# Order of expert weight loads, form of the router logits and place of three row weights in a one-core attention, expert and scan kernel

### What does this kernel compute?

```python
x = L0_attn_a_hidden_states                       # (8, 512, 256) float32
x = x + attention(_layernorm(x))
x = x + _L0_ffn_ref(_layernorm(x), ...)           # first experts
x = x + scan_block(_layernorm(x))                 # a state space scan
x = x + _L0_ffn_ref(_layernorm(x), ...)           # second experts

def _L0_ffn_ref(inputs, router_w, w1, w3, w2):    # E = 8 experts, K = 2
    logits = x @ router_w                         # 256 -> 8
    top_vals, top_idx = jax.lax.top_k(logits, K)
    importance = softmax(top_vals)
    one_hot = top_idx[..., None] == jnp.arange(E)[None, None, :]
    combine = jnp.sum(jnp.where(one_hot, importance[..., None], 0.0), axis=1)
    gate = jax.nn.silu(jnp.einsum('th,ehf->etf', x, w1))
    up = jnp.einsum('th,ehf->etf', x, w3)
    expert_out = jnp.einsum('etf,efh->eth', gate * up, w2)
    return jnp.einsum('te,eth->th', combine, expert_out)
```

### What was edited?

The weights of the second expert stage are loaded in the order 5, 6, 7, 0, 1, 2, 3, 4, and the table of tiles numbers the experts by that order. The router logits of the second experts are computed with the expert on the partition (8 x 512), copied by ScalarE and turned; the turns of the tokens stand one slot earlier for it. GpSimd finds the row weights of the second experts' first three tiles in the slot in which the first of them begins, and no longer six steps later. VectorE waits for the last tile inside the scan stage before it writes the tables again.

```diff
+LOADED_FIRST = 5
...
     def read_tables(self, dve, bank, loaded_first=0):
...
+        if loaded_first:
+            then(nc.vector.tensor_scalar(self.tsum[:, :], wide[:, 0, :], float(loaded_first - E), -float(E), ALU.is_ge, ALU.mult))
+            then(nc.vector.tensor_tensor(self.tsum[:, :], self.tsum[:, :], wide[:, 0, :], ALU.add))
+            then(nc.vector.tensor_scalar(self.tile_expert[:, :], self.tsum[:, :], float(2 * E - loaded_first), None, ALU.add))
+        else:
+            then(nc.vector.tensor_scalar(self.tile_expert[:, :], wide[:, 0, :], float(E), None, ALU.add))
...
+    def logits_by_expert(self, pe, r):
+        pe.wait_ge(self.xT_ready, HC * (r + 1))
+        for c in range(HC):
+            last = self.nc.tensor.matmul(self.logit_bank[0:E, :], self.router[:, c, :], self.xT[:, c, :], start=c == 0, stop=c == HC - 1)
+        last.then_inc(self.by_expert, 1)
+    def logits_out(self, act, r):
+        act.wait_ge(self.by_expert, r + 1)
+        self.nc.scalar.copy(self.lgT[:, :], self.logit_bank[0:E, :]).then_inc(self.lgT_ready, 1)
+    def turn_logits(self, pe, r):
+        pe.wait_ge(self.lgT_ready, r + 1)
+        for i in range(QT):
+            last = self.nc.tensor.transpose(self.logit_bank[:, i * E:(i + 1) * E], self.lgT[:, i * P:(i + 1) * P], self.ident[0:E, 0:E])
+        last.then_inc(self.routed, 1)
...
-                    sp.dma_start(w[:, e], w_dram[e].rearrange("(c p) f -> p c f", p=P)).then_inc(w_in, 16)
+                    sp.dma_start(w[:, e], w_dram[(e + loaded_first) % E].rearrange("(c p) f -> p c f", p=P)).then_inc(w_in, 16)
...
-                    i = tile_at(tile_step(b, n), 6)
-                    if i is not None:
-                        if i == LATE:
-                            for k in range(NY - 1):
-                                known(LATE + k)
-                        add_rows(i)
+                    if tile_step(b, n) == begins(LATE):
+                        for k in range(NY - 1):
+                            known(LATE + k)
+                    if tile_at(tile_step(b, n), 6) is not None:
+                        add_rows(tile_at(tile_step(b, n), 6))
...
-                        if n in (13, 14):
-                            way2.turned_out(act, b - 1, (n - 13,))
+                        if n in (12, 13):
+                            way2.turned_out(act, b - 1, (n - 12,))
                         if n == 15:
+                            way2.logits_out(act, b - 1)
                             way2.ratios(act, b - 1)
...
             dve.wait_ge(t_known, INSIDE)
+            dve.wait_ge(t_out, INSIDE)
             way2.find_tiles(dve, len(FULL_AT))
-            way2.read_tables(dve, pp)
+            way2.read_tables(dve, pp, LOADED_FIRST)
...
-                    if b >= 1 and n in (10, 11):
-                        if n == 10:
+                    if b >= 1 and n in (9, 10):
+                        if n == 9:
...
+                    if b >= 1 and n == 12:
+                        way2.logits_by_expert(pe, b - 1)
                     if b >= 1 and n == 13:
-                        way2.logits(pe, b - 1)
+                        way2.turn_logits(pe, b - 1)
...
-            way2.logits(pe, B - 1)
+            way2.logits_by_expert(pe, B - 1)
+            way2.turn_logits(pe, B - 1)
```

More of the change, by code:

```diff
@@ L833, in begin @@
         self.lg = sb("lg", [P, QT, E])
+        self.lgT = sb("lgT", [E, S]) if full_first else None
         self.top = [sb(f"top{c}", [P, QT]) for c in range(2)]
@@ L859, in begin @@
         self.xT_ready = sem("xT_ready")
+        self.by_expert = sem("by_expert")
+        self.lgT_ready = sem("lgT_ready")
         self.routed = sem("routed")
@@ L1065, in find_tiles, with read_tables @@
                                 ALU.mult).then_inc(self.cells_ready, 1)
-    def read_tables(self, dve, bank):
+    def read_tables(self, dve, bank, loaded_first=0):
         nc = self.nc
@@ L1076, in read_tables @@
         wide = bank[:, 288:288 + 2 * MTILES].rearrange("p (k t) -> p k t", k=2)
-        then(nc.vector.tensor_scalar(self.tile_expert[:, :], wide[:, 0, :], float(E), None, ALU.add))
+        if loaded_first:
[4 more added lines that the diff above has]
+            then(nc.vector.tensor_scalar(self.tile_expert[:, :], wide[:, 0, :], float(E), None, ALU.add))
         then(nc.vector.tensor_copy(self.tile_expert_f[:, :], wide[:, 0, :]))
@@ L1166, in finish_sp, with build_experts @@
         sp.wait_ge(self.pads_in, 16 * E)
-def build_experts(nc, sems, tag, cf, weights, weights_in, w_in, xs, total, tile_expert, tile_row, is_expert, stored, clear, load_next, n_tiles):
+def build_experts(nc, sems, tag, cf, weights, weights_in, w_in, xs, total, tile_expert, tile_row, is_expert, stored, clear, load_next, n_tiles, loaded_first):
     ident = cf[:, CF_ID:CF_ID + P]
@@ L1935, in _ @@
             way2.turned_out(act, B - 1)
+            way2.logits_out(act, B - 1)
             way2.ratios(act, B - 1)
@@ L2217, in states @@
                                 pe.wait_ge(way2.placed, b - 1)
-                        way2.turn(pe, b - 1, 1 - par, (n - 10,))
+                        way2.turn(pe, b - 1, 1 - par, (n - 9,))
+                    if b >= 1 and n == 12:
+                        way2.logits_by_expert(pe, b - 1)
                     if b >= 1 and n == 13:
-                        way2.logits(pe, b - 1)
+                        way2.turn_logits(pe, b - 1)
                     spread_c(b, par, n + 1)
@@ L2247, in _, with build_ffn @@
             way2.turn(pe, B - 1, (B - 1) % 2)
-            way2.logits(pe, B - 1)
+            way2.logits_by_expert(pe, B - 1)
+            way2.turn_logits(pe, B - 1)
             way2.count(pe, B - 1)
             way2.widen_tables(pe, pp, 2)
-def build_ffn(nc, sems, tag, cf, weights_in, xs, total, way, stored, clear=(), load_next=None, first=0, n_tiles=MTILES):
+def build_ffn(nc, sems, tag, cf, weights_in, xs, total, way, stored, clear=(), load_next=None, first=0, n_tiles=MTILES, loaded_first=0):
     with ExitStack() as ctx:
@@ L2264, in build_ffn @@
         build_experts(nc, sems, tag, cf, (w1, w3, w2), weights_in[1:], w_in, xs, total, way.tile_expert[:, first:], way.tile_row[:, first:],
-                      way.is_expert[:, first:, :], stored, clear, load_next, n_tiles)
+                      way.is_expert[:, first:, :], stored, clear, load_next, n_tiles, loaded_first)
 def build_layers(nc, hidden, cf_in, cb_in, attention_in, mamba_in, ffn_in, out):
@@ L2339, in build_layers @@
             keep3.close()
-            build_ffn(nc, sems, "f2", cf, ffn_in, xs2, out_rows, way2, pool_dmas[1][1], first=AHEAD_OF_TWO, n_tiles=MTILES - AHEAD_OF_TWO)
+            build_ffn(nc, sems, "f2", cf, ffn_in, xs2, out_rows, way2, pool_dmas[1][1], first=AHEAD_OF_TWO, n_tiles=MTILES - AHEAD_OF_TWO,
+                      loaded_first=LOADED_FIRST)
 def _tables(np, bf16):
```

### What did one profiled run look like?

How to read it: one execution, slowest core, us unless ns; L and a number is a source line. 1 busy time by engine, 2 the same in 40 slices (tenths; PEclk the granted TensorE clock), 3 DMA queues, 4 the chain that set the end, 5 groups by cost and what they waited for, 6 DMA issues and landing times. The chain is left out here.

```text
span 2406.3 us, 28737 instructions
## 1 busy us (share of the span) xinstructions
PE 1943.0 (81%) x8486; PEld 1090.7 (45%) x8487; DVE 1277.0 (53%) x2369; ACT 1030.4 (43%) x1821; POOL 746.3 (31%) x949
## 2 busy tenths in 40 slices
PE   2777887888888399689997979796779793299998
PEld 1344444444454256344454444454345452166665
DVE  4645555554562322206877777777767794022222
ACT  1143334334434122266775757574557471022222
POOL 0002011111111124233635545454325553044443
PEclk9689989989999699899999999998889896699999
DMA  4804134044040273455553635351245452622221
GB/s 138 158 2 106 35 75 100 32 83 93 15 106 29 67 244 51 113 164 161 156 152 117 175 113 168 117 165 53 88 139 164 122 156 71 221 47 42 45 44 24
DMA packets 173547, 249.64 MB, mean 104 GB/s; under 512 B 17872, under 2 KB 120592, under 8 KB 170256
## 3 DMA queue, kind: packets, MB, share of 16 engines
q1 hardware_dynamic: 142896, 203.64, 29.7%
q0 software_dynamic: 30528, 44.49, 9.4%
HBM read 188.21 MB, written 61.55 MB: 104 GB/s over the span
## 5 line engine op out<-in xcount | busy, mean ns | idle before, releaser
L1982 DVE TENSOR_TENSOR_SCAN ma_hs<-ma_dA,ma_dBx 128x1024 f32<-128x1024 f32 x128 | 301.6, 2357 | 0.0
L460 DVE TENSOR_REDUCE rowmax<-mx 128x1 f32<-128x384 f32 (+3 forms) x352 | 211.6, 638 | 156.0 <-PE mx L609 152.7
L388 ACT ACTIVATE probs<-sc 128x384 f32<-128x384 f32 (+1 forms) x384 | 184.1, 528 | 247.6 <-PE sc L640 245.7
L2141 PE MATMUL ma_yp<-ma_hC,cf 128*128 128x512 f32 x512 | 250.1, 611 | 0.0
L1992 DVE TENSOR_TENSOR ma_hC<-ma_hs,ma_bC 128x1024 f32<-128x1024 f32 x128 | 155.7, 1217 | 151.9 <-issue 151.5
L1313 DVE TENSOR_TENSOR f_hid<-f_gate,f_up_p 128x512 f32<-128x512 f32 x76 | 52.2, 687 | 336.3 <-PE f_up_p L1363 336.3
L607 PE MATMUL mx<-KS,QS 96*128 96x384 bf16 (+3 forms) x512 | 147.6, 336 | 69.7 <-DVE rowmax L460 62.1
L1358 PE MATMUL f_gate_p<-f_w,f_exT 128*128 x304 | 147.0, 607 | 35.6 <-DMA f_w<-in_w_dram 34.3
L1913 ACT ACTIVATE ma_dA<-ma_dt,ma_A 128x511 f32<-128x511 f32 x256 | 170.3, 715 | 0.4
L652 PE MATMUL O<-probs,V 128*32 128x512 f32 (+3 forms) x1024 | 160.1, 457 | 12.1 <-ACT probs L388 12.1
L1154 POOL DMA_INDIRECT expert_rows_f<-f_xh,f_slot_now x128 | 149.4, 1167 | 41.8 <-issue 41.8
(11 more groups left out here) (271 smaller groups left out, 3546.8 us busy)
## 6 DMA issues: line engine op xcount, KB each, us to landing
ma_tw<-in_w_dram SPq DMA_DIRECT2D x204, 512.0 KB, 4.0
f_w<-in_w_dram SPq DMA_DIRECT2D x48, 512.0 KB, 5.0
qk_parts<-parts SPq DMA_DIRECT2D x8, 1536.0 KB, 6.1
f_xin<-expert_rows_f POOLq DMA_DIRECT2D x76, 132.5 KB, 2.4
ma_txin<-expert_rows_f SPq DMA_DIRECT2D x68, 132.5 KB, 3.7
QS<-qk_parts SPq DMA_DIRECT2D x16, 384.0 KB, 8.5
KS<-qk_parts SPq DMA_DIRECT2D x16, 384.0 KB, 10.3
QS<-qk_parts SPq DMA_DIRECT2D x16, 256.0 KB, 10.8
```

The costliest lines, as they stand in the source:

```text
L388: nc.scalar.activation(probs[h % 4][:, c0:c1], sc[n][:, 0:c1 - c0], ACT.Exp, scale=HD ** -0.5).then_inc(exp_done, 1)
L460: nc.vector.tensor_reduce(rowmax[:, i, h:h + n], mx[u % 2][:, 0:n * (i + 1) * P].rearrange("p (h k) -> p h k", h=n), AX.X, ALU.max).then_i ...
L1982: nc.vector.tensor_tensor_scan(hs[n % 2][:, :, :].rearrange(flat), dA[n % AHEAD][:, :, :].rearrange(flat), dBx[n % 2][:, :, :].rearrange(f ...
L2141: last = nc.tensor.matmul(yp[:, c, :], ident, hC[n % 2][:, c, :], start=n == 0, stop=n == NS - 1)
```

### How fast was the old version?

| | before |
|---|---|
| median of 3 runs (lowest to highest), us | 2405.46 (2403.8 to 2407.49) |
| the profiled execution: its time, its span, us | 2408.22, 2406.3 |
| busy, us: PE, PEld, DVE, ACT, POOL | 1943.0, 1090.7, 1277.0, 1030.4, 746.3 |
| first expert stage while it loads, 845.50 to 894.00 us | PE 47.61 us busy, 166 matmul records, clock 0.95, 253 GB/s |
| second expert stage, 2088.70 to 2137.00 us | PE 47.38 us busy, 168 matmul records, clock 0.96, 99 GB/s |
| second expert stage, 2137.00 to 2396.00 us | PE 258.07 us busy, 977 matmul records, clock 1.00, 41 GB/s |
| from the end of the scan to the first gate, 1985 to 2088 us | PE 20.66 us busy, clock 0.58 |

### What was predicted before the run?

The prediction took waits for weight loads and row shares as removable, and charged the logits: 2405.5 - 34.1 - 11 + 3 = 2363 us. It stated 2362 us, range 2354 to 2373 us.

### Did it help?

Change in run time: -1.5%.

| | before | after |
|---|---|---|
| median (lowest to highest, runs), us | 2406.47 (2403.8 to 2410.24, 4) | 2370.2 (2368.9 to 2371.26, 4) |
| ratio to before, 95% interval | 1 | 0.9845 (0.983 to 0.986) |
| the profiled execution: span, us | 2406.3 | 2368.1 |
| first weight load of the second expert stage to its first gate matmul, us | 41.87 | 8.62 |

What follows compares the result with a forecast made beforehand.

Steps and rivals of the forecast that it cites:

- 34.1 us for five loads that no longer stand before the first gate matmul: Start of second expert stage: with expert 5 loaded first, only its 6.75 us of loading precedes the gate, 34.1 us less.
- No second wait, and the traffic costs nothing: Second expert stage: later experts load at 6.9 us each, nearly a tile's TensorE time, so no further wait or slowdown.
- 11 us for the row weights found earlier: Scan stage: finding row shares six steps earlier removes ScalarE's 13.5 us and TensorE's 13.2 us waits; 11 us gained.
- 3 us for the logits: Tail and seven scan-stage batches: added copy and turns, partly hidden by GpSimd's queue, charged as 3 us more together.
- The strongest way to the other side: Scan stage: ScalarE's logits copy holds TensorE over 7 us in seven batches, returning 49 us, near 2412 us; slower 0.03.

### Why was the prediction near, and why it was too low by 8 us?

The forecast was 2362 us, the kernel took 2370.2 us. The main cause of the measured gain is the order of the weight loads. Before, the second expert stage's first tile belonged to expert 5, and six experts of 6.9 us each were loaded before it could be multiplied; with the load order changed alone the kernel took 34.2 us less (2406.26 to 2372.07 us). The earlier row weights alone gave 10.4 us, and the logits part alone cost 8.9 us; together that is 35.7 us, and 36.3 us were measured.

- *34.1 us for five loads that no longer stand before the first gate matmul.* Right, in size and in mechanism: 34.2 us alone. In the whole change the last to arrive is no longer a load but the rows of the first tile, so the time from first load to first gate fell by 33.2 us (41.87 to 8.62 us) and not by 33.8 us as with the order alone. With expert 4 loaded first in the whole change, one more load came before the first gate, first load to gate grew from 8.6 to 14.8 us, and the kernel took 2374.58 us instead of 2370.2 us.
- *No second wait, and the traffic costs nothing.* Right: with seven experts still loading at 254 GB/s, TensorE was busy 47.3 of the first 48.2 us of the stage, and from first gate to end it took 317.4 us with the order changed alone, against 317.5 us before.
- *11 us for the row weights found earlier.* Right within the interval: alone they gave 10.4 us (6.5 to 13.5). Batch 5 fell from 127.5 to 114.9 us, and ScalarE's single wait of 13.5 us was gone.
- *3 us for the logits: 2 us behind the last batch, of which 1.3 us hidden, about 0.5 us of TensorE in each of seven batches, and a little waiting for the copy.* This step failed. The logits part alone cost 8.9 us, and the whole change without it took 2361.2 us, 9.0 us less than with it. What the prediction priced was there or smaller. In each batch TensorE's logits took 2.29 us (1.88 and 0.41 us) instead of 1.85 us, near the 0.5 us more that it charged. Behind the last batch it charged 2 us, and the new form took 4.58 us instead of 3.62 us, 1.0 us more. GpSimd's queue did hide that, but its last scatter started 0.75 us later all the same, since the scatter of rows before it, for which it waits, landed later. What it left out, and so put at nothing, was the part of the diff that moves the two turns of the tokens one slot earlier. Moved alone, with the old logits, they cost 5.1 us (ratio 1.0024, 1.0012 to 1.0035), though they add no work. Of the 8.2 us between forecast and measurement, 5.9 us are this step (8.9 instead of 3 us).
- *Why a moved turn costs.* It now stands in TensorE's order ahead of a spread that VectorE waits for, and makes VectorE 0.45 us late there, and 0.24 us late one scan further. That moved the meetings of VectorE's scans with GpSimd's long element-wise operations. In batch 1 the scan had started 0.08 us before the GpSimd operation and taken 2.28 us, with GpSimd held to 4.36 us; with the turns moved it started 0.16 us behind and took 4.33 us, and the batch grew from 112.5 to 114.7 us. The Trainium skill, "SBUF — State Buffer", section "Who interferes with whom", says that a VectorE instruction with two inputs in SBUF contends with GpSimd's reads, and that issue order decides who blocks; this trace agrees, with 2.28 against 4.33 us for the same scan.
- *The strongest way to the other side: ScalarE's copy holds TensorE over 7 us a batch.* It did not happen. Ahead of the turns of the logits TensorE waited for that copy only once, 0.7 us behind the last batch, and in none of the seven batches, in the trace of the whole change and in that of the logits part alone.

What lies between the whole logits part (8.9 us) and the turns alone (5.1 us) can be read from one trace of each. The seven batches took 6.1 us more than before with the first and 5.7 us with the second, so nearly all the time lost in the batches goes with the turns. From the last batch to the first gate it was 1.9 against 0.4 us more. From the first gate to the end it was 318.2 against 317.5 us, as the clock rose later. The new passes over the logits were not timed without the moved turns, and the intervals of the two costs (7.5 to 16.6 us and 2.9 to 8.4 us) overlap.

What stays open: where the moved turns cost their time outside batch 1. In the trace with them alone the scans of all seven batches were busy only 1.0 us longer, of 5.7 us, and with the whole logits part they were busy 0.6 us less while the batches took 6.1 us more. Open is also why GpSimd's scatter behind the last batch lands later with the new logits (it waited 2.5 to 2.8 us in the three traces with them, 1.6 to 1.7 us in the five without), and why the clock rises later.

### What carries over to other kernels?

When a stage loads its weights in a fixed order, read which of them the first piece of work needs, and start there: the gain is the loads that stood before it, as long as the loads behind it keep ahead of the work. Price the moved instructions of a change as carefully as the added ones: a piece moved ahead of what another engine waits for delays that engine even where it adds no work. When a change has several parts, time each alone; here the kernel is 9 us faster without its logits part (2361.2 against 2370.2 us).

### What did the runs show of the hardware that was not expected?

VectorE's scan over 1024 elements mostly takes 2.28 us, and up to 4.4 us when it starts just behind a GpSimd tensor_tensor of the same size, which itself goes from 2.35 to 4.36 us when the scan came first; 0.24 us of shift turned one into the other. All 20 scans over 3.9 us in the eight traces started 0.06 to 0.51 us behind a long operation of GpSimd; with load order and row weights changed and nothing else there was none. Such meetings also move a batch without any change in the program: batch 3, in the same code, took 119.45 us in the trace of the kernel before and 116.17 us in that of the load order alone, with one scan of 4.33 us in the first.
